# Both half sums of a pair in one unit, for nine pairs of units

**Trace summary.** The page is one execution under the profiler, slowest core; times in us unless marked ns, Lnnn a source line. Parts: engine busy times, 40 slices in busy tenths (PEclk is TensorE's granted clock), DMA queues, the critical chain, the costliest instruction groups (busy, mean ns, idle before and its releaser), DMA issues.

```text
span 5192.2 us, 188745 instructions
## 1 busy us (share of the span) xinstructions
PE 4789.9 (92%) x85070; PEld 2900.1 (56%) x85070; DVE 4914.1 (95%) x4674; ACT 3857.5 (74%) x6536; POOL 4880.2 (94%) x1288
## 2 busy tenths in 40 slices
PE   7989989999899999989999899998999989899887
PEld 4555555555555555555556555555555555555554
DVE  7999999999999999999999999999999999999996
ACT  5687877878777787777868778777787877766564
POOL 4999999999999999999999999999999999999996
PEclk9999999999999999999999999999999999999999
DMA  8755656656565565655656566565655656556553
GB/s 209 203 185 194 180 195 182 195 185 185 198 179 199 178 188 196 179 198 181 191 188 178 196 181 191 193 178 201 173 197 189 181 197 182 190 181 184 193 185 119
DMA packets 578054, 970.74 MB, mean 187 GB/s; under 512 B 294593, under 2 KB 328162, under 8 KB 511714
## 3 DMA queue, kind: packets, MB, share of 16 engines
q1 hardware_dynamic: 327394, 948.32, 55.8%
q10 hardware_dynamic: 249856, 10.36, 3.4%
HBM read 872.60 MB, written 85.98 MB: 185 GB/s over the span
## 4 chain that ended last, share of the span: by engine, by line
PE 33%; DVE 24%; POOL 19%; issue 15%; DMA 5%; ACT 2%; SPq 1%; DVEq 0%; POOLq 0%; ACTq 0%
DVE H L645 21%; POOL H L864 17%; PE pUB L971 14%; PE Y L997 11%; PE pP L935 3%; PE pP L929 3%; DMA Bd<-scratch_diag 2%; DVE cv L596 2%; DMA Cb<-scratch_c 2%; ACT dA L422 1%; POOL lnv L842 1%; DMA scratch_ut<-uto 1%; POOL duo L853 1%; PE pA L1011 1%; POOL dto L847 1%
## 5 line engine op out<-in xcount | busy, mean ns | idle before, releaser
L645 DVE TENSOR_TENSOR_SCAN H<-dA,pUB 128x512 f32<-128x512 f32 x4096 | 4642.2, 1200 | 207.9 <-PE pUB L971 168.5
L864 POOL TENSOR_TENSOR H<-H,Cb 128x2048 f32<-128x2048 f32 x1024 | 4639.6, 4556 | 210.2 <-DVE H L645 204.5
L422 ACT ACTIVATE dA<-DT,w_negA 128x512 f32<-128x512 f32 x4096 | 2623.3, 713 | 1131.6 <-DVE H L645 1127.7
L971 PEld LDWEIGHTS pUB<-Bd,UT 64*64 64x64 f32 x65536 | 1863.8, 133 | 1357.4 <-DVE H L645 618.7
L971 PE MATMUL pUB<-Bd,UT 64*64 64x128 f32 x65536 | 2222.7, 274 | 341.7 <-DVE H L645 265.3
L997 PE MATMUL Y<-H,w_ident 64*64 64x512 f32 x16384 | 1968.3, 594 | 14.9 <-POOL H L864 12.4
L997 PEld LDWEIGHTS Y<-H,w_ident 64*64 64x64 f32 x16384 | 600.8, 134 | 605.7 <-issue 578.8
L929 PE MATMUL pP<-hT,w_Win 128*128 128x512 f32 x480 | 241.0, 625 | 0.0
L935 PE MATMUL pP<-U,w_dt_w 128*128 128x512 f32 x480 | 238.0, 618 | 0.0
L422 ACT ACT_TABLE_LOAD x178 | 228.4, 1283 | 7.1 <-issue 3.4
L1011 PE MATMUL pA<-w_Wf,XNT 128*128 128x256 f32 x496 | 142.7, 412 | 7.5 <-DVE X L600 6.1
(11 more groups left out here) (151 smaller groups left out, 1708.3 us busy)
## 6 DMA issues: line engine op xcount, KB each, us to landing
Cb<-scratch_c SPq DMA_DIRECT2D x512, 1024.0 KB, 5.3
Bd<-scratch_diag SPq DMA_DIRECT2D x510, 512.0 KB, 6.7
ZL<-scratch_z SPq DMA_DIRECT2D x64, 256.0 KB, 8.5
scratch_z<-zo SPq DMA_DIRECT2D x62, 256.0 KB, 5.7
scratch_dt<-dto SPq DMA_DIRECT2D x60, 256.0 KB, 6.0
scratch_ut<-uto SPq DMA_DIRECT2D x60, 256.0 KB, 5.7
DT<-scratch_dt SPq DMA_DIRECT2D x60, 256.0 KB, 5.1
UT<-scratch_ut SPq DMA_DIRECT2D x60, 256.0 KB, 5.6
```

Source lines behind the costliest of these rows:

```text
L422: last = nc.scalar.activation(dA[:, n % DAR, j, :], DT[:, k, :], ACT.Exp, scale=c["negA"][:, k, GS * blk + j:GS * blk + j + 1])
L645: last = nc.vector.tensor_tensor_scan(H[:, u % HR, 2 * i + j, :], dA[:, n % DAR, 2 * i + j, :], pUB[:, i, :].rearrange("p (t s) -> p s t", ...
L864: nc.gpsimd.tensor_tensor(h, h, Cb[:, blk % 2], ALU.mult).then_inc(times_c, 2)
L971: last = nc.tensor.matmul(out, UT[rows, k, j * P + h * HP:j * P + h * HP + HP], Bd[rows, blk % 2, i, j * P:(j + 1) * P].rearrange("p (t s) ...
```

**Starting point.**

| | us |
|---|---|
| median of 3 (lowest, highest) | 5190.07 (5186.37, 5193.97) |
| the profiled execution, its span | 5194.16, 5192.2 |
| TensorE busy (matmuls) | 4789.9 (92%) |
| VectorE busy | 4914.1 (95%) |
| GpSimd busy | 4880.2 (94%) |
| ScalarE busy | 3857.5 (74%) |
| VectorE idle before scans, of that put down to forcings | 207.9, 168.5 |
| GpSimd idle before its products, of that put down to scans | 210.2, 204.5 |

**Task.**

```python
xz = h @ Win
x_ssm, z = jnp.split(xz, 2, axis=-1)
x_ssm = silu(conv(x_ssm) + conv_b)             # four taps along time
dt = softplus(x_ssm @ dt_w + dt_b)
Bt, Ct = x_ssm @ Bp, x_ssm @ Cp
def step(state, inp):
    dA = jnp.exp(dt_t[:, :, None] * A[None])
    state = state * dA + (dt_t * x_t)[:, :, None] * B_t[:, None, :]
    y_t = jnp.einsum('bds,bs->bd', state, C_t)
y = (y + x_ssm * D) * silu(z)
return x + y @ Wout
```

**Modification.** A table names nine units that take both half sums of their pair, each with the neighbour that then takes none. In a unit of the table half 0 goes right behind `other`, between the two forcings, and half 1 stays behind the second forcing. The other units keep their half sum; `skip_over` stays where it was.

```diff
--- before.py
+++ after.py
@@ -40,6 +40,7 @@
 PES = {"xs": (0, 5, 10, 15), "z": (3, 8, 13, 18), "BC": ((20, 22),), "turn b": (24,), "dt": ((26, 28), (32, 34), (40, 42), (48, 50)),
        "turn u": (38, 46, 54, 59), "turn 1": (23, 25), "turn c": (36, 39), "turn 3": (56, 60)}
 LATER = {"y": ((7, 12), (17, 19)), "ffn 1": ((27, 29), (31, 33)), "ffn c": ((41, 43), (44, 45))}
+TAKES = {4: 3, 6: 5, 9: 10, 11: 12, 14: 13, 16: 15, 21: 22, 47: 48, 49: 50}
 EL = P * T
 
 
@@ -1091,14 +1092,21 @@
 
             def sum_states(b, n, scan, close):
 
-                p, half = (n - 4, 1) if n % 2 == 0 else (n - 3, 0)
-                if scan and p >= 0:
-                    if p % HALF == 0 and half == 0:
-                        skip_over(b, p)
-                        skip_over(b, p + 1)
-                    add_states(b, p, half)
-                if close and p < 0:
-                    add_states(b - 1, GN + p, half)
+                p = n - 4 if n % 2 == 0 else n - 3
+                if scan and p >= 0 and p % HALF == 0 and n % 2:
+                    skip_over(b, p)
+                    skip_over(b, p + 1)
+                if n not in TAKES.values():
+                    half = 1 if n in TAKES or n % 2 == 0 else 0
+                    if scan and p >= 0:
+                        add_states(b, p, half)
+                    if close and p < 0:
+                        add_states(b - 1, GN + p, half)
+
+            def sum_early(b, n, scan):
+
+                if scan and n in TAKES:
+                    add_states(b, n - 4 if n % 2 == 0 else n - 3, 0)
 
             def step(b, scan, close, proj, ffn):
                 for n in range(GN):
@@ -1107,6 +1115,7 @@
                     if proj and n + 1 == GN:
                         force(b + 1, 0, 0)
                     other(b, n, close, proj, ffn)
+                    sum_early(b, n, scan)
                     if scan and n + 1 < GN:
                         force(b, n + 1, 1)
                     if proj and n + 1 == GN:
```

**Predicted.** Three engines nearly full: GpSimd rules from about unit 32 to unit 6, VectorE's scans, delayed by TensorE, in units 7 to 31. About 2.2 to 2.5 us in each of 15 steps, some 33 us, gave 5222 us, range 5193 to 5243.

**After the run.** Slower: a run takes 0.61% more time than it did.

The changed kernel takes 5217.41 us (median of 5 executions, 5215.33 to 5222.42) against 5186.93 us before (5 executions): 30.5 us more, a ratio of 1.0061 with a 95% interval of 1.005 to 1.0072. The forecast was 5222 us. The profiled execution has a span of 5214.8 us.

The account below looks back on a forecast made before the run.

Parts of the forecast that it names:

- Only waits of VectorE in units 7 to 31 count: Units 7 to 31: only VectorE delays there reach the end; pairs 4/3, 6/5, 47/48, 49/50 worth about nothing.
- The mechanism of the two pairs: Pairs 9/10 and 21/22: early half sum fills TensorE's empty slot; 1.55 us of waiting, net about +1.2 and +1.3.
- Pairs 11/12, 14/13 and 16/15 only move a short wait: Units 11 to 16: one short wait moves elsewhere, as VectorE convolutions give TensorE time in units 12 and 17.
- The way to the other side: Piece units: relieved, TensorE makes up double sums without waits; some 0.8 us a step vanish, 5178 us; chance faster 0.13.
- The sum: 15 steps with projections: about 2.2 to 2.5 us lost in each, some 33 us, for 5222 us.

**Why the prediction was right, and where its sizes were off.**

A unit is four scans on VectorE, and before each two of them TensorE must have done a forcing, the matmuls that form their input. Between forcings TensorE also has half sums (of the scanned states into Y) and pieces (of projections and other layers) to do; a slot is the time from one forcing's start to the next.

**The main cause.** In units 9 and 21 TensorE used to have an empty slot between two forcings, in which it caught up after a run of pieces. The change put a half sum there, so that units 9 and 21 do both half sums of their pair and units 10 and 22 none. With those two pairs alone changed the kernel took 5213.34 us against 5186.75, 26.6 of the 30.5 us, and with just the early half sums of units 9 and 21 left out of the full change, which is less work, it took 5173.48. With the early half sums put behind the second forcing it took 5223.37: the amount of work counts, not its place in the unit. The section from unit 9 to 12 grew by 1.00 us a step and that from 21 to 25 by 1.06, 2.06 x 15 = 31 us.

**Only waits of VectorE in units 7 to 31 count, as GpSimd sets the pace in the rest of a step.** This held, but for its edge. With the seven other pairs alone changed the time was 5184.8 us, no difference, although VectorE then waits 0.28 and 0.52 us in the two halves of unit 49 (means of 14 steps). In that stretch GpSimd's timeline has no idle time; around units 8 to 13 of the full change it has one before nearly every product:

```profile
2701.52 4.55 POOL L865 TENSOR_TENSOR H<-H,Cb 128x2048 f32<-128x2048 f32 x1 [0.41 <-DVE H L646]
2707.03 4.57 POOL L865 TENSOR_TENSOR H<-H,Cb 128x2048 f32<-128x2048 f32 x1 [0.96 <-DVE H L646]
2712.82 4.52 POOL L865 TENSOR_TENSOR H<-H,Cb 128x2048 f32<-128x2048 f32 x1 [1.22 <-DVE H L646]
```

The edge lies earlier than unit 7: before the change GpSimd already waited for the scans of unit 5 in 11 of 14 steps (mean 0.82 us). With the seven pairs, among them the two at units 3 to 6, that wait stood at unit 6 instead (0.60 us).

The Trainium skill, "Perfetto Trace Analysis", section Identifying the Most-Contended Engine, finds the bottleneck by the occupancy of the engines. Over the span that leaves VectorE at 95% and GpSimd at 94% before the change; the trace agrees with the rule only where it is read stretch by stretch. In one step before the change, units 7 to 31 last 124.97 us, of which GpSimd is busy 113.78 (91%), VectorE 121.05 (97%) and TensorE's matmuls 121.97 (98%); units 32 to 63 last 157.02 us, and there GpSimd is busy 156.59 (99.7%), VectorE 148.86 (95%).

**The mechanism of the two pairs.** It was forecast that half sum, half sum and piece follow each other with no slack and that each slot takes longer than its two scans: that is the order in TensorE's timeline, and the three waits stand where they were forecast. Their size was too large: 0.45 + 0.45 + 0.65 = 1.55 us was forecast and 0.16 + 0.35 + 0.52 = 1.03 measured. The mis-sized term is a half sum with its forcing, taken as 2.70 us from a row in which the forcing stood before a piece (0.98 us to the next start); before another half sum the forcing takes 0.87 and the slot 2.59, so it overruns 2.24 us of scans by 0.35. Three slots then overrun by 0.35 + 0.35 + 0.66 = 1.36 us. Most of the 0.33 between that and the 1.03 in the idle column is no gain: two scans behind a wait take 2.33 us by themselves, 0.09 more than the 2.24 us in an unbroken row, three times 0.09 = 0.27 in all. Less the wait before unit 12 that went (0.26, with its 0.09), 1.36 makes 1.01, and the section grew by 1.00 us. Forecast were 1.2 and 1.3 us for the two sections, where 1.55 less 0.26 and less 0.20 would have been 1.29 and 1.35; measured were 1.00 and 1.06.

**Pairs 11/12, 14/13 and 16/15 only move a short wait.** Nearly so: the wait of 0.32 us before unit 17 became one of 0.18 in unit 16 (mean of 14 steps), and the wait of 0.26 before unit 12 went only where pair 9/10 was changed. What was not foreseen is that TensorE, with no half sum left in unit 12, pauses 1.86 us there in the full change, and that its clock may fall behind the pause. It fell in 5 of 14 steps; the section from unit 12 to 15 was then about 0.9 us longer, of which about 0.4 came back by unit 18, so some 3 us of an execution. With the seven other pairs alone the pause was 0.92 us, and this section was as long as before in every step.

**The way to the other side** was that TensorE makes up the double sums without waits, for 5178 us. It does so in unit 47, behind which VectorE does not wait, but not behind the pieces of units 8 and of 18 to 20, where unit 10 and unit 22 already began late (0.20 and 0.35 us) before the change.

**The sum.** 33 us was forecast and 30.5 measured. The two sections give 31 us rather than the 37.5 of 1.2 and 1.3. The forecast of 33 us took the lower end of its 2.2 to 2.5 us a step; measured were 2.16 from unit 9 to 25, 0.10 of it in units 12 to 21. So that the total came within 3 us is in part luck: roundings to the low side and a loss that was not foreseen made up for slots that were taken as too long. The two parts of the change, run alone, give 26.6 and -2.0 us, 6 less than together. About 3 of that is the clock behind unit 12, which fell in the full change and in neither part; the rest is within the scatter of the runs.

**What to carry to other kernels.**

An empty slot on a nearly full engine can be slack that the slots before it have already spent: before filling one, add up the work from the last moment at which that engine was on time, not the work of the one unit. First see which engine sets the pace in that stretch, since a wait of 0.52 us lengthened the step where VectorE set the pace and cost nothing where GpSimd did. A slot's price is best read from start to start in a row with the same neighbours, as the price depends on what comes next: here a forcing took 0.87 us before a half sum and 0.98 before a piece.

**What the runs showed of the hardware.**

Two scans behind a wait take 2.33 us, in an unbroken row 2.24 (8.98 us for eight): each wait costs VectorE 0.09 us beyond what the idle column shows.

TensorE's clock can fall after a short pause in a busy stretch. In each of 14 steps of the full change TensorE waited 1.86 or 1.87 us for a scan before it formed the input of unit 14; in 9 of them the granted clock stayed at full, in 5 it fell. With the two pairs at units 9 and 21 alone changed, TensorE's longest pause around units 11 to 13 was 1.58 us, with the other seven alone 0.92, and the section from unit 12 to 15 was equally long in all 14 steps of each. One of the 5, in windows of time of the full change (columns: window, its length, busy us of TensorE's matmuls, its weight loads, VectorE, ScalarE and GpSimd with instructions, granted clock, DMA share, GB/s):

```profile
core 0: us, PE busy (x) PEld busy (x) DVE busy (x) ACT busy (x) POOL busy (x), PEclk, DMA share, GB/s
...
2712.70:2714.20 1.50, 1.10 (x32) 0.86 (x32) 1.50 (x2) 1.50 (x3) 1.39 (x1) 1.00 0.96 257
2714.20:2715.70 1.50, 0.03 (x4) 0.06 (x4) 1.50 (x3) 1.04 (x2) 1.50 (x1) 0.95 0.98 382
2715.70:2717.60 1.90, 1.90 (x33) 1.57 (x33) 1.90 (x3) 0.00 (x0) 1.64 (x1) 0.50 0.94 365
2717.60:2719.00 1.40, 1.40 (x6) 0.82 (x3) 1.40 (x2) 0.62 (x1) 0.51 (x1) 0.51 0.34 130
2719.00:2720.20 1.20, 1.20 (x7) 0.22 (x5) 1.20 (x2) 1.20 (x3) 1.20 (x1) 1.00 0.00 0
```

TensorE's timeline shows the price: the forcing takes 1.99 us instead of 1.10, the piece 2.65 instead of 1.98.

```profile
2712.70 1.10 PE L972 MATMUL pUB<-Bd,UT 64*64 64x128 f32 x32
2715.67 1.99 PE L972 MATMUL pUB<-Bd,UT 64*64 64x128 f32 x32 [1.87 <-DVE H L646]
2717.59 2.65 PE L930 MATMUL pP<-hT,w_Win 128*128 128x512 f32 x4
```

The Trainium skill, "TensorE: Matmul & The Clock Gate", Part 1, says that the clock is gated between two levels, 1.2 and 2.4 GHz, by how busy TensorE has been of late. The trace agrees: the granted clock is 1.00 of full before the fall and 0.50 behind it, and in the step shown it fell at the end of a pause. Why the same pause was followed by a fall in some steps only, these runs do not show.
